# Two layers of attention on one core: head norms and a residual addition move from VectorE to GpSimd

### What does this kernel compute?

```python
def attn(xin):                                   # layer 1
    qkv = (xin @ Wqkv.T + qkv_bias).reshape(Bs, Lx, 3, H, D)
    ...
    sm = jnp.exp(jnp.minimum(scale_mul_log, jnp.log(jnp.float32(100.0))))
    qn = q / jnp.maximum(jnp.linalg.norm(q, axis=-1, keepdims=True), 1e-12) * sm
    kn = k / jnp.maximum(jnp.linalg.norm(k, axis=-1, keepdims=True), 1e-12)
    p = jax.nn.softmax(jnp.einsum('bhqd,bhkd->bhqk', qn, kn) + attn_bias, axis=-1)
    o = jnp.einsum('bhqk,bhkd->bhqd', p, v)
    o = jnp.transpose(jnp.einsum('bhqk,bhkd->bhqd', p, v), (0, 2, 1, 3)).reshape(Bs, Lx, Cx)
    return o @ Wproj.T + bproj
x = x + attn(_ln(x) * (scale1 + 1.0) + shift1) * gamma1
h = _gelu_tanh((_ln(x) * (scale2 + 1.0) + shift2) @ Wfc1.T + bfc1)
x = x + (h @ Wfc2.T + bfc2) * gamma2
```

### What was edited?

The three Newton steps and the scaling run on GpSimd after `square_heads`, each step in four instructions in place of three and each waiting for the one before it; VectorE signals the start value with `norms_started`, and `norm_stack` waits for `norms_ready`. The residual's addition of layer 1 runs on GpSimd after `add_bias`, except that of the last unit. The diff, cut to its core:

```diff
...
@@ -343,12 +344,36 @@
                 pool.wait_ge(q_biased, at)
                 pool.tensor_tensor(raw_a[:, t, :], raw[:, t, :], raw[:, t, :], ALU.mult).then_inc(squares_ready, 1)
 
+            pool_steps = [0]
+
+            def pool_wait(ins):
+
+                pool_steps[0] += 1
+                ins.then_inc(pool_step, 1)
+                pool.wait_ge(pool_step, pool_steps[0])
+
+            def head_norms(n):
+
+                pool.wait_ge(norms_started, n - B + 1)
+                for _ in range(3):
+                    pool_wait(pool.tensor_tensor(nt_a[:], rs[:], rs[:], ALU.mult))
+                    pool_wait(pool.tensor_tensor(nt_b[:], nt_a[:], ss[:], ALU.mult))
+                    pool_wait(pool.tensor_scalar(nt_a[:], nt_b[:], -0.5, 1.5, ALU.mult, ALU.add))
+                    pool_wait(pool.tensor_tensor(rs[:], rs[:], nt_a[:], ALU.mult))
+                pool.tensor_tensor(rs[:, :, 0:H], rs[:, :, 0:H], sm[:].unsqueeze(1).to_broadcast([P, NT, H]),
+                                   ALU.mult).then_inc(norms_ready, 1)
+
             def add_bias(m):
 
                 L, b = m // B, m % B
                 pool.wait_ge(xn_ready, NT * (m + 1))
                 pool.tensor_tensor(xs[:, b], xs[:, b], bg[:, b, L - 1].unsqueeze(1).to_broadcast([P, NT, C]),
                                    ALU.add).then_inc(bias_added, 1)
+
+            def add_residual(p):
+                pool.wait_ge(pair_taken, 2 * (DI["projected", p] + 1))
+                pool.wait_ge(bias_added, p % B + 1)
+                pool.tensor_tensor(xs[:, p % B], xs[:, p % B], scaled, ALU.add).then_inc(x_ready, 1)
 
             def split_w(n):
                 w, hi, lo = ((wfc1_sb, w1_hi[:], w1_lo[:]), (wfc2_sb, w2_hi[:], w2_lo[:]))[n]
@@ -414,11 +439,16 @@
                 add_bias(nn)
                 if k == 2:
                     split_w(1)
+                if layer(k - 1) == 1:
+                    add_residual(k - 1)
                 make_rstd(k + 3)
                 if nn < UNITS:
                     square_heads(nn, 0)
                     clear_maxima(nn)
                     square_heads(nn, 1)
+                    if k == 2:
+                        pool.wait_ge(sm_ready, 1)
+                    head_norms(nn)
             add_bias(NORMS - 2)
             make_rstd(NORMS - 1)
             add_bias(NORMS - 1)
@@ -669,19 +699,11 @@
             def head_norms_start():
                 i32 = mybir.dt.int32
                 step(nc.vector.tensor_scalar(ss[:], ss[:], 1e-24, None, ALU.max))
-                step(nc.vector.tensor_scalar(rs[:].bitcast(i32), ss[:].bitcast(i32), -0.5, float(0x5f3759df),
-                                             ALU.mult, ALU.add))
-
-            def head_norms_newton():
-                step(nc.vector.scalar_tensor_tensor(nt_a[:], rs[:], -0.5, rs[:], ALU.mult, ALU.mult))
-                step(nc.vector.tensor_tensor(nt_b[:], nt_a[:], ss[:], ALU.mult))
-                step(nc.vector.scalar_tensor_tensor(rs[:], nt_b[:], 1.5, rs[:], ALU.add, ALU.mult))
-
-            def head_norms_scale():
-                step(nc.vector.tensor_tensor(rs[:, :, 0:H], rs[:, :, 0:H],
-                                             sm[:].unsqueeze(1).to_broadcast([P, NT, H]), ALU.mult))
+                nc.vector.tensor_scalar(rs[:].bitcast(i32), ss[:].bitcast(i32), -0.5, float(0x5f3759df),
+                                        ALU.mult, ALU.add).then_inc(norms_started, 1)
 
             def norm_stack(n, t):
+                dve.wait_ge(norms_ready, n - B + 1)
                 dve.wait_ge(shifted_written, NG * (n - 1))
                 nc.vector.tensor_tensor(
                     stack[:, n % 2, t, :, 0:D], raw[:, t, :].rearrange("p (h d) -> p h d", d=D),
@@ -715,11 +737,13 @@
                 if L == 0:
                     nc.vector.tensor_tensor(xs[:, b], xs[:, b], new, ALU.add).then_inc(pair_taken, 2)
                 else:
+
                     nc.vector.tensor_tensor(scaled, new, gamma[:, b, 0, :].unsqueeze(1).to_broadcast([P, NT, C]),
                                             ALU.mult).then_inc(pair_taken, 2)
-                    dve.wait_ge(pair_taken, 2 * (DI[use] + 1))
-                    dve.wait_ge(bias_added, b + 1)
-                    nc.vector.tensor_tensor(xs[:, b], xs[:, b], scaled, ALU.add).then_inc(x_ready, 1)
+                    if p == UNITS - 1:
+                        dve.wait_ge(pair_taken, 2 * (DI[use] + 1))
+                        dve.wait_ge(bias_added, b + 1)
+                        nc.vector.tensor_tensor(xs[:, b], xs[:, b], scaled, ALU.add).then_inc(x_ready, 1)
 
             def split_h(i):
                 dve.wait_ge(xb_taken, XI["norm", UNITS + i] + 1)
@@ -759,9 +783,6 @@
                 n, nn, p = k + 1, k + 2, k - 1
                 maxima(k, 2, 0)
                 maxima(k, 2, 1)
-                if n < UNITS and layer(n) == 1:
-                    head_norms_newton()
-                    head_norms_scale()
                 divide(k, 0)
                 if k == 1:
                     count_biased(0)
@@ -837,7 +856,6 @@
             unit(0)
             unit(1)
             unit(2)
-            dve.wait_ge(sm_ready, 1)
             dve.wait_ge(gamma_in, 16)
             for k in range(3, UNITS):
                 unit(k)
```

More of the change, by code:

```diff
@@ L248, in build @@
                                                             sem("maxima_cleared"))
+        norms_started, pool_step, norms_ready = sem("norms_started"), sem("pool_step"), sem("norms_ready")
         stack_ready, shifted_written, shifted_taken = sem("stack_ready"), sem("shifted_written"), sem("shifted_taken")
```

### What does the profiler show before the change?

How to read it: one execution, slowest core, us unless ns; L and a number is a source line. 1 busy time by engine, 2 the same in 40 slices (tenths; PEclk the granted TensorE clock), 3 DMA queues, 4 the chain that set the end, 5 groups by cost and what they waited for, 6 DMA issues and landing times.

```text
span 277.9 us, 6181 instructions
## 1 busy us (share of the span) xinstructions
PE 258.5 (93%) x2472; PEld 179.1 (64%) x2472; DVE 185.8 (67%) x511; ACT 143.2 (52%) x260; POOL 79.5 (29%) x130
## 2 busy tenths in 40 slices
PE   8998799999979999999999999998886999999991
PEld 3654466576647656755665665665463689999991
DVE  2347654866793446658986897899758168958561
ACT  2233355545535544556777777777685552425230
POOL 3311931391978232223304424230200203000000
PEclk9999999999999999999999999999999599999997
DMA  7992034004000000000000000000000000101101
GB/s 191 367 330 58 0 110 198 1 2 151 4 0 4 2 0 2 2 0 2 0 2 0 4 0 4 2 0 0 2 2 1 2 0 2 38 0 40 38 2 42
DMA packets 8189, 11.16 MB, mean 40 GB/s; under 512 B 1496, under 2 KB 7008, under 8 KB 8032
## 3 DMA queue, kind: packets, MB, share of 16 engines
q1 hardware_dynamic: 7456, 10.67, 11.8%
q10 hardware_dynamic: 704, 0.08, 0.2%
HBM read 9.69 MB, written 1.06 MB: 39 GB/s over the span
## 4 chain that ended last, share of the span: by engine, by line
PE 86%; DVE 7%; ACT 3%; issue 2%; DVEq 0%; ACTq 0%
PE ps L955 12%; PE ps L1030 10%; PE ps L1048 9%; PE ps L1142 9%; PE ps L1156 8%; PE ps L998 6%; PE ps L961 5%; PE ps L1076 4%; PE ps L1020 4%; PE ps L1055 4%; PE ps L904 3%; PE ps L987 3%; PE ps L1009 3%; DVE stack L695 3%; PE ps L937 2%
## 5 line engine op out<-in xcount | busy, mean ns | idle before, releaser
L695 DVE TENSOR_REDUCE stack<-ps 128x2 f32<-128x324 f32 (+1 forms) x128 | 67.5, 586 | 32.9 <-PE ps L998 32.7
L483 ACT ACTIVATE prob<-ps 128x768 f32<-128x768 f32 (+1 forms) x64 | 55.2, 915 | 30.0 <-PE ps L1030 30.0
L1030 PE MATMUL ps<-q,qk 32*128 32x256 f32 (+1 forms) x512 | 34.0, 380 | 0.1
L1048 PE MATMUL ps<-prob,vaug 128*32 128x256 f32 (+1 forms) x512 | 31.4, 363 | 2.6 <-ACT q L477 1.6
L1030 PEld LDWEIGHTS ps<-q,qk 32*128 32x128 f32 x512 | 23.6, 186 | 10.4 <-issue 9.5
L322 POOL TENSOR_SCALAR var_eps<-mv 128x2 f32<-128x2 f32 x12 | 2.6, 221 | 92.5 <-DVE mv L631 92.5
L536 ACT ACTIVATE prob<-ps,bfc_sb 128x256 f32<-128x256 f32 x32 | 15.0, 474 | 25.9 <-PE ps L1142 25.9
L955 PE MATMUL ps<-wqkv_sb,hT 128*128 128x512 f32 (+1 forms) x64 | 23.0, 492 | 0.0
L1048 PEld LDWEIGHTS ps<-prob,vaug 128*32 128x32 f32 x512 | 13.9, 110 | 14.1 <-issue 5.6
L477 ACT ACTIVATE q<-ps 128x256 f32<-128x256 f32 x32 | 12.2, 382 | 15.1 <-PE ps L1009 14.9
L1142 PE MATMUL ps<-h_hi,w_lo 128*128 128x256 f32 x64 | 19.2, 300 | 0.6 <-ACT prob L483 0.6
(11 more groups left out here) (123 smaller groups left out, 517.0 us busy)
## 6 DMA issues: line engine op xcount, KB each, us to landing
w_ada_sb<-in_w_ada1T SPq DMA_DIRECT2D x1, 1536.0 KB, 8.6
w_ada_sb<-in_wfc1T SPq DMA_DIRECT2D x1, 1024.0 KB, 5.0
gamma<-gamma_dram SPq DMA_DIRECT2D x1, 1024.0 KB, 6.6
w_ada_sb<-in_wfc2T SPq DMA_DIRECT2D x1, 1024.0 KB, 5.7
out<-xs SPq DMA_DIRECT2D x4, 256.0 KB, 2.6
wqkv_sb<-in_wqkvT SPq DMA_DIRECT2D x2, 384.0 KB, 8.9
xs<-in_x SPq DMA_DIRECT2D x2, 256.0 KB, 4.1
w_ada_sb<-in_w_adaT SPq DMA_DIRECT2D x1, 512.0 KB, 4.2
```

The lines of the kernel that those rows point to most:

```text
L483: nc.scalar.activation(prob[:, g % 2, 2 * a:2 * a + 2, 0:cols], ps[:, bank:bank + 2, 0:cols], ACT.Exp, scale=scale).then_inc(exp_done, 1)
L695: nc.vector.tensor_reduce(stack[:, k % 2, :, GROUP * g + 2 * a + j, D], ps[:, bank_of(*use) + j, 0:cols].rearrange("p (t k) -> p t k", t=N ...
L1030: last = mm(ps[:, bank, col:col + T - q0], qk[slot(j), key_at(k, g), kt * P:(kt + 1) * P], q2[slot(j), g % 2, q0:T], start=not opened, sto ...
L1048: last = mm(ps[slot(j), OB, q0:T], vaug[L][:, k % 2, kt, j if L == 0 else GROUP * g + j, :], prob[:, g % 2, j, kt * T:kt * T + T - q0], st ...
```

### How fast was the old version?

| what | us |
|---|---|
| median of 3 runs | 278.54 |
| the profiled execution's own time | 280.14 |
| its span | 277.9 |
| busy in the span: TensorE / VectorE / ScalarE / GpSimd | 258.5 / 185.8 / 143.2 / 79.5 |
| 158 to 180 us (unit 5, about): TensorE / VectorE / GpSimd busy | 21.90 / 18.71 / 7.06 |
| 180 to 203 us (unit 6, about): TensorE / VectorE / GpSimd busy | 20.38 / 19.66 / 4.70 |
| 203 to 225 us (unit 7, about): TensorE / VectorE / GpSimd busy | 18.92 / 11.47 / 2.19 |
| mean of the Newton instructions on VectorE, L676 / L677 / L678 (12 each) | 0.224 / 0.225 / 0.225 |
| scaling, L681 (4) | 0.192 |
| residual's addition, L722 (4) | 0.691 |
| split of the normed activations in unit 6, L730 | 0.69 |

### What did the forecast say?

TensorE was taken to set layer 1's pace until 180 us, then a chain of waits through VectorE. The terms, -0.73 + 0.5, about -0.2 us, gave 278.3 us, range 276.8 to 280.2.

### Faster or slower?

The kernel now needs 1.0% more time.

The changed kernel took 281.47 us (median of 4 runs, 278.59 to 282.76) against 278.20 us before (276.62 to 279.21): a ratio of 1.0101, 95% interval 1.0057 to 1.0145. The profiled execution took 281.93 us with a span of 280.1 us; before, its profiled execution had 277.9 us of span. Timed again in more rounds the ratio was 1.0059 (1.0023 to 1.0095). By these ratios it is slower, by some 1.6 to 2.8 us. Ratios and their intervals are of the executions in the fast one of two states and are not quotients of the medians given.

The account below looks back on a forecast made before the run.

Parts of the forecast that it names:

- The overlap: GpSimd's values and bias addition, 1.3 us each, pushed onto VectorE's stack products; charged as a 0.5 us loss.
- units 4 and 5 were TensorE's: Layer 1, 158 to 180 us: TensorE works 21.90 of 22 us, so what leaves VectorE there is off the path.
- The saving of the residual's addition: VectorE's chain after the transposes ending at 185.75 us: 0.69 us plus about 0.04 us of issue, saving 0.73 us.
- the Newton steps would give nothing on VectorE: Nine instructions per unit, about 0.22 us each, before 185.75 us, where VectorE waits for TensorE anyway: no gain.
- The thirteen: GpSimd's added dependent instructions per unit: 0.39 us each, about 5 us, norms at about 185.6 us, some 0.8 us early.
- The residual's addition on GpSimd: Takes 1.29 us, ends near 189.7 us; the statistics begin only at 192.8 us, so no wait.
- The way to a slower time that the prediction named: Thirteen at 0.55 us each: stack products wait 1.3 us, slowed 1 us; 280.1 us. Slower by over 0.5% given 0.20.

### Why was the prediction wrong?

The prediction was 278.3 us within 276.8 to 280.2, no difference that counts; the kernel took 281.47 us, ratio 1.0101 (1.0057 to 1.0145), and 1.0059 (1.0023 to 1.0095) when timed again.

The main cause: the thirteen dependent instructions that GpSimd got per unit delay its next two, the values and the bias addition, until they run beside VectorE's two stack products. The pair of products then takes 2.64 us in place of 1.28. The traces place the loss between the first divisions of attention outputs of units 3 and 7: 93.24 us with the change, 92.17 before. With those two GpSimd instructions held back until the products were done, and all moved work left on GpSimd, the pair took 1.28 us again and this stretch 91.94 us. The kernel took 277.77 us (ratio 0.9966), but 1.02 us of that was won between units 1 and 2, where the same wait ended an overlap that the kernel before has too. With two of the three Newton steps left out, so that the two instructions ran before the products without any wait, the pair took 1.28 us and the stretch 91.93 us (279.04 us, ratio 0.9977). With nothing moved and only those two instructions delayed, the pair took 2.37 us, the stretch 94.67 us and the kernel 281.88 us (ratio 1.0090). So for the loss in this stretch the collision is needed and it is enough.

- The overlap was foreseen, at 0.5 us, and this is the step that failed: it was mis-sized. The trace had a price for it, a VectorE subtraction at 1.67 in place of 0.69 us beside one GpSimd addition, about 1 us for one collision. Here two products met two GpSimd instructions, and the pair lost 1.36 us. Half of one collision was charged for two.
- The overlap was charged to unit 6 only, since units 4 and 5 were TensorE's. A busy TensorE absorbs what VectorE saves, and it absorbed about 1 us of loss: in unit 3 the pair took 2.23 us in place of 1.29 and the stretch to unit 4 was 24.58 us against 24.59. But its slack is no shelter for a loss of this size: the stretches that start in units 4 and 5, with the pair at 2.72 and 2.64 us, grew from 23.32 to 23.64 and from 23.33 to 23.55 us, as the maxima behind the products came too late for TensorE, which had not waited for them there before and now waited 0.4 us in each.
- The saving of the residual's addition was put at 0.73 us, its length in the chain. Moved alone it shortened the stretch from unit 6 to unit 7 by 0.30 us (20.93 to 20.63), as TensorE's scores then became what the maxima wait for. In company with the slow products the saving was larger: with the norms moved and the addition kept on VectorE, units 5 and 6 were each 0.72 us longer, and the kernel took 282.08 us (ratio 1.0147).
- In unit 6 the terms add up: the products' part of the chain +1.27 us (3.00 against 1.73), the addition -0.73, together +0.54; measured 21.47 - 20.93 = 0.54.
- Right: the Newton steps would give nothing on VectorE and be ready in time. With the two instructions held back, taking the steps off VectorE brought nothing over moving the addition alone (91.94 and 91.86 us from unit 3 to unit 7). The thirteen took 4.78 us (182.35 to 187.13; 5 had been estimated) and were 0.83 us early (0.8 estimated). The residual's addition on GpSimd ended at 192.54 us, the statistics began at 195.01: no wait, as forecast.
- The way to a slower time that the prediction named, GpSimd too slow at 0.55 us an instruction, did not happen: they took 0.37 us each, gaps included. The loss came with the norms in time.

The Trainium skill, "SBUF — State Buffer", section "Who interferes with whom", says that a VectorE instruction with two SBUF inputs contends with a GpSimd instruction that reads SBUF, and that the pair of ports which the two engines share is an exclusive lock. The trace agrees: each product ended 0.55 to 0.56 us after the GpSimd instruction beside it, as the subtraction from which the overlap was priced already did in the kernel before (236.60 against 236.05), and a multiplication with one operand in PSUM kept its 0.68 us beside the same GpSimd addition that stretched its neighbour from 0.69 to 1.07 us.

Open: between units 3 and 7 the traces account for 1.07 us, 0.4%. The second comparison's interval holds that, the first comparison's begins at 0.57%. Whether the change loses a little more elsewhere was not settled; single executions of the kernel before already spread from 276.60 to 281.13 us. Part of this spread goes with the granted TensorE clock: a mean of 0.998 or more over the execution was seen in 12 of 51 later executions of the kernel before, which took 276.76 to 278.51 us, and in none of the 16 of the changed kernel. Whether the change has a hand in that is not shown.

### What carries over to other kernels?

Before work moves to an engine that is mostly idle, list what that engine does next and where it will land in the other engines' time: the moved work was on time here, and the instructions queued behind it did the damage. For GpSimd beside VectorE, price each VectorE instruction that reads two SBUF tensors and comes to lie beside GpSimd work as if it waited for that instruction to end; a wait that keeps the two apart cost nothing here and recovered the whole loss between units 3 and 7. Such overlaps can sit in a kernel already: the same wait won 1.02 us in layer 0, where nothing had been moved. A length in the chain of waits need not be what its removal gives: look for what arrives next (here TensorE's scores, which left 0.30 of 0.73 us when the addition alone was moved).

### What was not expected of the hardware?

- The exchange is mutual: beside the products GpSimd's bias addition took 1.72 in place of 1.27 us, and its values 1.66 in place of 1.28 us where the products had begun first.
- A GpSimd product of a tensor with itself is shorter than one of two tensors: 293 against 320 ns at 64 elements.
- Identical work at the start varied: the same 20 products took 5.93 to 7.37 us in the eight profiles of this study. In the two with the shortest products (5.93 and 5.97 us) the granted clock then stood at 0.50 (1.2 GHz) from 11 to 14 us, where the others had 1.00; TensorE had been busy without a gap from 6 to 10 us in all eight. In these two unit 0's first division came 29.3 us after the products, in the others 28.0 to 28.3.
- The granted clock fell to 0.50 once more behind unit 7's first division, in the kernel before after a stretch in which TensorE was busy for 2.1 of 4 us (212 to 216). From 210 to 232 us it averaged 0.92 in three profiles and 0.84 in five, and from that division to the end it took 69.4 to 69.7 us in the three and 70.4 to 71.1 in the five, the kernel before and both profiles of the change among these. The span of one execution can therefore mislead by more than 1 us; the stretch from unit 3 to unit 4 took 24.58 to 24.59 us in all eight.
